# Table loads of ScalarE and the order of a turn's lists on three engines

### What does this kernel compute?

```python
# block 1 (tok), per clip: x is 750 x 128, 8 heads of 16
q, k, v = heads(x @ q_w + q_b), heads(x @ k_w + k_b), heads(x @ v_w + v_b)
q = q * mask_of_top_fifth(sum(q * q))          # 150 queries kept in each head
attn_out = softmax(q @ k.T / 4) @ v @ o_w + o_b
h1 = layernorm(x + attn_out); h2 = layernorm(h1 + relu(h1 @ f1_w + f1_b) @ f2_w + f2_b)
h = maxpool2(relu(conv3(h2 + attn_out)))       # 375 x 128
# block 2 (attn)
xn = rms(layernorm(h)); xs, z = split(xn @ W_in)
xs = silu(depthwise_conv4(xs)); dt = softplus(xs @ W_dt + b_dt)
y_ssm = (scan(xs, dt, xs @ W_B, xs @ W_C) + xs * D_param) * silu(z)
h = h + r + concat(y_ssm @ W_out, gelu(xn @ W_ffn1) @ W_ffn2) @ W_merge
# block 3 (ffn): top-1 routing of layernorm(h) over 16 experts, with a capacity
h = h + where(kept, x @ expert_w[e].T + expert_b[e], x) * p_top
```

### What was edited?

The two table loads leave the function that computes the gates and stand in ScalarE's list of the turn: the gelu table is loaded before the first relu, and the table of ln and exp after the third relu. Some steps change places in the lists of TensorE, ScalarE and VectorE. No step is added or left out.

```diff
@@ TensorE, turn @@
                 if C: project(c)
                 if Y: all_experts(c - 1, 1)
+                if A: scores(a, 1)
+                if Bb: widen(b, 0)
                 if C: c_widen(c, 0)
                 if Y: all_experts(c - 1, 2)
                 if Z: slots_step(1)
-                if A: scores(a, 1)
-                if Bb: widen(b, 0)
                 if A: scores(a, 2)
...
                 if A: scores(a, 5)
-                if Bb: narrow(b, 1)
                 if C: gram(c)
                 if Y: all_experts(c - 1, 5)
                 if Z: slots_step(1)
+                if Bb: narrow(b, 1)
                 if A: max_rows(a)
@@ ScalarE, gates @@
             def gates(c):
-                act.preload_act_table_set("gelu_and_others")
...
-                act.preload_act_table_set("natural_log_exp_and_others")
@@ ScalarE, turn @@
-                if C: c_square(c, 0)
+                if A: copy_keys(a)
...
-                if A: copy_keys(a)
+                if C: c_square(c, 0)
                 if A: copy_queries(a)
                 if C: block_scale(c, csteps)
+                if Bb: squares(b, 1)
+                if Z: slots_step(1)
                 if C: c_deviation(c, 0, csteps)
-                if Bb: squares(b, 1)
-                if Z: slots_step(1)
                 if Bb: deviation(b, 1, bsteps)
                 if C: filter_in(c)
+                if C: act.preload_act_table_set("gelu_and_others")
                 if Bb: rectify(b, 0)
                 if Z: slots_step(1)
                 if C: gates(c)
...
                 if Bb: rectify(b, 1)
                 if Bb: rectify(b, 2)
                 if Z: slots_step(1)
+                if C: act.preload_act_table_set("natural_log_exp_and_others")
                 if C: softplus(c)
                 if Z: slots_step(1)
+                if Bb: rectify(b, 3)
                 if C: states(c)
-                if Bb: rectify(b, 3)
...
+                if Bb: pool_out(b)
                 if A: copy_heads(a)
                 if A and more: copy_x(a + 1)
-                if Bb: pool_out(b)
@@ VectorE, turn @@
                 if A: means(a); copy_values(a)
+                if A: mean_out(a)
                 if A and more: copy_places(a + 1)
+                if C: c_normed(c)
+                if Z: slots_step(1)
                 if C: block_in(c)
                 if Y: add_experts(c - 1, 0)
-                if C: c_normed(c)
                 if Y: add_experts(c - 1, 1)
-                if Z: slots_step(1)
                 if A: block_queries(a)
-                if A: mean_out(a)
+                if A: spread_kept(a, 0)
                 if A: row_max(a, 0)
...
                 if C: scaled(c)
                 if Z: slots_step(1)
-                if A: spread_kept(a, 0)
+                if A: spread_kept(a, 1); spread_kept(a, 2)
                 if C: scan_out(c, csteps)
...
                 if C: c_normed3(c)
                 if Z: slots_step(1)
-                if A: spread_kept(a, 1); spread_kept(a, 2)
                 if C: route(c, csteps)
```

More of the change, by code:

```diff
@@ L1437, in turn @@
                 if Z and c > ND: copy_own(c - 1)
-                if C: c_square(c, 0)
+                if A: copy_keys(a)
                 bsteps = Steps(b, 2) if Bb else None
                 csteps = Steps(c, 3) if C else None
-                if A: copy_keys(a)
+                if C: c_square(c, 0)
                 if A: copy_queries(a)
                 if C: block_scale(c, csteps)
-                if C: c_deviation(c, 0, csteps)
                 if Bb: squares(b, 1)
                 if Z: slots_step(1)
+                if C: c_deviation(c, 0, csteps)
                 if Bb: deviation(b, 1, bsteps)
                 if C: filter_in(c)
+                if C: act.preload_act_table_set("gelu_and_others")
                 if Bb: rectify(b, 0)
```

### Where does the old version spend its time?

The page is one execution under the profiler, slowest core; times in us unless marked ns, Lnnn a source line. Parts: engine busy times, 40 slices in busy tenths (PEclk is TensorE's granted clock), DMA queues, the critical chain, the costliest instruction groups (busy, mean ns, idle before and its releaser), DMA issues.

```text
span 2649.5 us, 46758 instructions
## 1 busy us (share of the span) xinstructions
PE 2299.5 (87%) x16830; PEld 1298.6 (49%) x16830; DVE 1713.1 (65%) x3462; ACT 1249.4 (47%) x1850; POOL 1545.4 (58%) x1834
## 2 busy tenths in 40 slices
PE   9767998999889998888999999889889999897863
PEld 5434544555555554544555555555445555554542
DVE  2665666676666667666676666666666666665563
ACT  6322555444544545555444544544554445544420
POOL 2244666655655566766655555566766655540667
PEclk9868999999999999999999999999999999998987
DMA  9124411111111100111111111100111111111542
GB/s 222 48 57 126 131 42 42 42 42 42 42 42 42 42 25 23 34 40 40 40 40 40 39 39 38 34 21 20 37 37 37 37 37 37 37 32 26 125 100 56
DMA packets 139157, 134.73 MB, mean 51 GB/s; under 512 B 16829, under 2 KB 133929, under 8 KB 137190
## 3 DMA queue, kind: packets, MB, share of 16 engines
q1 hardware_dynamic: 123494, 123.43, 18.3%
q0 software_dynamic: 15616, 10.69, 1.7%
HBM read 100.91 MB, written 42.07 MB: 54 GB/s over the span
## 4 chain that ended last, share of the span: by engine, by line
PE 58%; DVE 16%; ACT 11%; issue 8%; POOL 1%; DMA 1%; DVEq 0%; ACTq 0%; POOLq 0%; SPq 0%
PE ps L1013 7%; PE ps L989 6%; PE ps L1007 5%; PE ps L980 5%; PE ps L914 4%; PE ps L926 4%; PE ps L879 4%; PE ps L945 4%; PE ps L861 3%; PE ps L894 2%; DVE nmax L1590 2%; PE ps L955 2%; PE ps L1080 2%; PE ps L852 2%; ACT L1352 2%
## 5 line engine op out<-in xcount | busy, mean ns | idle before, releaser
L768 POOL TENSOR_SCALAR pick<-kept_iota,place 125x150 f32<-125x150 f32 x1488 | 1244.1, 854 | 80.2 <-PE ps L879 65.3
L798 POOL DMA_INDIRECT slots<-rows,slot x90 | 109.6, 1218 | 777.2 <-DVE slot L1867 682.7
L1590 DVE TENSOR_REDUCE nmax<-ps 100x4 f32<-100x1500 f32 x192 | 329.5, 1716 | 92.9 <-PE ps L894 89.3
L1279 ACT ACTIVATE probt<-ps 125x1200 f32<-125x1200 f32 x192 | 224.7, 1170 | 93.1 <-PE ps L917 89.1
L989 PE MATMUL ps<-cen,f1w 128*128 128x375 f32 x512 | 210.2, 536 | 41.2 <-ACT ff L1319 29.5
L914 PE MATMUL ps<-bq,kt 32*125 32x300 f32 x1536 | 166.5, 506 | 42.1 <-ACT probt L1279 24.5
L1319 ACT ACTIVATE ff<-ps,vec 128x750 f32<-128x750 f32 x128 | 113.4, 886 | 182.6 <-PE ps L989 179.0
L894 PE MATMUL ps<-kt,bq 32*100 32x375 f32 x1536 | 176.4, 530 | 15.9 <-DVE nmax L1590 12.1
L827 POOL DMA_INDIRECT out<-pick,xc x128 | 129.6, 1012 | 72.8 <-DVE pick L1894 38.3
L998 PE MATMUL ps<-ff,f2c 128*128 128x375 f32 x512 | 171.7, 477 | 0.0
L989 PEld LDWEIGHTS ps<-cen,f1w 128*128 128x128 f32 x512 | 96.7, 204 | 146.7 <-ACT ff L1319 69.9
(11 more groups left out here) (312 smaller groups left out, 4558.5 us busy)
## 6 DMA issues: line engine op xcount, KB each, us to landing
spread<-place_scratch SPq DMA_DIRECT2D x64, 585.9 KB
spread<-place_scratch SPq DMA_DIRECT2D x64, 293.0 KB
slots<-empty SPq DMA_DIRECT2D x8, 1950.0 KB, 20.8
probt<-slots SPq DMA_DIRECT2D x16, 975.0 KB
p_xin<-in_x SPq DMA_DIRECT2D x32, 336.0 KB
xin<-in_x SPq DMA_DIRECT2D x32, 336.0 KB
out<-rows SPq DMA_DIRECT2D x32, 187.5 KB
out<-pick,xc POOLq DMA_INDIRECT x128, 3.8
```

Source lines behind the costliest of these rows:

```text
L768: last = pool.tensor_scalar(pick[:, c, KTOP * h:KTOP * h + KTOP], kept_iota[0:LC, :], place[:, c, h:h + 1], None, ALU.is_equal)
L1279: act.activation(probt[:, c, :, :], ps[0:LC, 0:NP, 0:PQ], ACT.Exp).then_inc(sA["prob_ready"], 1)
L1590: dve.tensor_reduce(nmax[:, n, m, :], ps[0:QC, 0:NP, 0:LH], AX.X, ALU.max, negate=True)\
```

### What were the times without the change?

| | before |
|---|---|
| median of three runs | 2649.73 us (2646.63 to 2650.91) |
| profiled execution, time / span | 2651.21 us / 2649.5 us |
| mean granted TensorE clock | 0.939 of full speed |
| TensorE products busy | 2299.5 us, 87% |
| VectorE busy | 1713.1 us, 65% |
| GpSimd busy | 1545.4 us, 58% |
| ScalarE busy | 1249.4 us, 47% |
| chain of work that ended last | PE 58%, DVE 16%, ACT 11%, issue 8% |

### What was expected?

The prediction took TensorE, busy for 87% of the span, to set the pace. From 2650 us it took 80 us for the loads and added 19 us for the narrowing product: 2589, say 2590 us, range 2568 to 2624.

### What happened to the run time?

New time over old: 0.9694, so faster.

| | before | after |
|---|---|---|
| median | 2650.32 us (2646.63 to 2651.52, 4 runs) | 2568.76 us (2566.66 to 2570.09, 4 runs) |
| ratio | | 0.9694, 95% interval 0.9677 to 0.9711 |
| profiled execution, time / span | 2651.21 / 2649.5 us | 2569.20 / 2567.5 us |
| mean granted TensorE clock | 0.939 | 0.954 |

What follows compares the result with a forecast made beforehand.

Steps and rivals of the forecast that it cites:

- The prediction's turn of about 74 us: Middle of the run: a turn of about 74 us leaves TensorE only a few idle stretches.
- The gelu load goes into ScalarE's wait and costs nothing there: Ahead of the first relu: the 1.28 us load moves into ScalarE's 3.62 us without work, at no cost there.
- The second load goes where ScalarE waits: Behind the second and third relu: the 1.28 us load goes where ScalarE waits for TensorE.
- 80 us for the loads: Both table loads: about 2.5 us of the 2 x 1.28 us back in each of 32 turns, 80 us.
- the waits of 1.78 and 1.47 us: TensorE's waits for the first gelu and later a relu tile, each following a 1.28 us load with ScalarE otherwise idle.
- a short wait for the normed tile: TensorE's new order: the price of putting scores and the relu's product ahead of the gelu product; no size given.
- 19 us charged for the later narrowing product: Second narrowing product behind gram products: ends about 1.5 us later, ScalarE's passes hit the maxima copy; 0.6 us a turn.
- VectorE's mask pass fits into its wait: Ahead of the first row maximum: a pass of about 1 us fits the 1.62 us wait if its copy landed.
- the strongest way to the other side: Mask pass late, row maximum and normed tile 2 us back: about 2656 us; chance of slower 0.08.

### Why was the prediction right in direction and short by a quarter?

**The cause of the gain.** Forecast were 2590 us, with 2568 to 2624 as the range; 2568.76 us were measured, less than 1 us inside its lower end: the direction and the load's part were foreseen, that the range held is luck. Moving the two table loads off the stretch where TensorE waits for ScalarE is the main cause: with the loads moved alone the kernel took 2590.34 us, 60 of the 81.6 us; with the lists reordered alone it took 2657.7 us, 0.3% more than before. The loads are still made and still take 1.28 us each. The lists add their 21 us only on top of the moved loads; at the full clock the turn goes from 69.30 to 68.57 us by them, 0.73 us or 22 us over 30 turns.

**Two parts, waits and clock.** Over 30 turns from the second to the last but one the mean turn fell from 72.53 us ((2432.17 - 256.24) / 30) to 69.69 us ((2349.70 - 258.99) / 30), 2.84 us or 85 us in all; the turns begin 2.75 us later in the run after, which gives about 3 us back. (The prediction's turn of about 74 us was one of the longest.) Free of clock falls the turn is 70.52 us before (measured with TensorE's waits at the maxima filled with idle products) and 68.57 us after: 1.95 us a turn, 58 us, are waits. What is left, 0.89 us a turn or 27 us, is the clock that falls less often. The first number comes from a kernel with extra products, so the split is good to a few tenths of a us a turn, not better. The clock itself lost 83.7 us in these turns before and 34.1 us after, more than the 27 us, since a fall does not always lengthen the turn by what it loses. Of waits and clock, the prediction's sum had only the waits.

**The gelu load goes into ScalarE's wait and costs nothing there.** Right. Putting this load alone back cost 1.23 us in a turn at the full clock, and 39 us in all. Nearly all of that is the load; 26 of 30 turns then hold a fall of the clock instead of 12, but that adds only about 0.3 us to the mean turn.

**The second load goes where ScalarE waits.** Wrong as worded. It starts 0.01 us after the third relu and softplus starts at its end; no wait hides it, and it is on the chain that ends last. ScalarE's wait, 1.99 us, is ahead of the third relu. The load gains because TensorE now gets the second and third relu earlier and has work meanwhile. No run put this load alone back. By estimate it is worth about 0.8 us a turn: with both loads back the usual turn, with one fall, was 72.20 us, and with the gelu load alone back it was 71.36 us. With the lists as before, the delay returned as a wait of 1.51 us for the fourth relu (0.16 us before); the changed list puts that relu ahead of two copies, and 0.50 us is left.

**80 us for the loads.** Over-sized, and for an incomplete reason; that the whole change brought 81.6 us is chance. At the full clock the loads alone shorten the turn from 70.52 to 69.30 us, 1.22 us (37 us over 30 turns) and not 2.5 us; the rest of their 60 us is the clock, by subtraction. The prediction read the waits of 1.78 and 1.47 us as the prize. It named a short wait for the normed tile but gave it no price, and did not ask what else TensorE would wait for next: after, the waits for VectorE's maxima and normed tile are 0.38, 0.67 and 0.52 us.

**19 us charged for the later narrowing product.** This step failed, in size and in sign. The prediction let ScalarE's two passes on that product run into the copy of the maxima, which the next scores need. They end as the maxima arrive, so the wait for the copy is 0.51 us as before. Put back to its old place, the product makes the kernel 1.95%, about 52 us, slower, and not 19 us faster. With the two waits behind it filled with products whose results are unused, that old place gives 68.59 us a turn without a fall, where the changed kernel has 68.57 us: the effect is the clock, which the prediction's sum did not contain. The other moves of the lists together cost 30 us on top of the moved loads (ratio 0.9889 with them, 0.9775 without), also a term that the sum lacked.

**VectorE's mask pass fits into its wait.** Right: 0.64 of the 1.62 us of that wait was left, and the strongest way to the other side, a late mask pass that delays the maxima, did not come about.

**The clock and the load.** Before, the clock went to half behind waits of only 0.81 and 0.51 us in 26 of 30 turns. The Trainium skill, "TensorE: Matmul & The Clock Gate", section "A second HAM failure mode: psum-queue depth-cycling", tells of a bf16 kernel in which frequent micro-idles between groups of products made the clock oscillate between half and full. The traces agree with it, for products mostly in f32. A load took 1.28 us in every turn; the activation ahead ends 0.01 us before it, and the next starts 0.02 us behind it where there is no wait. The Trainium skill, "ScalarE: Activation LUTs", section "What ACT_TABLE_LOAD costs", gives about 1.28 us for a load and 2.66 us in all with a drain. The traces agree with the first; the drain is not seen here, and the measurement decides.

### What carries over to other kernels?

Put a table load where its engine waits for the engine that sets the pace, and then look for the step that takes over the delay: here the next relu, which had to move too. Where TensorE paces the kernel, list its waits together with the granted clock of the us behind them: a short wait whose neighbour is a fall of the clock costs more than its length, and the order of independent products ahead of it can decide whether the fall comes. Filling such a wait with products whose results nobody reads is a quick test of how much the clock takes, and in one kernel here it was a gain of 3.1% by itself, in the other 1.1%.

### What did the runs show of the hardware that was not expected?

- In the kernel with the loads moved and all lists changed, the same products with nearly the same waits gave half clock for 6.8 us of each turn, or full clock in most turns, by one place in the list: 71.73 us against 68.57 us a turn. What decides it is open. Neither the kind of product directly ahead of the two waits (gram products, 32 rows deep, or narrowing products, 128 rows deep) nor the length of the waits sorts the kernels by itself; among those with the gram products ahead, the falls grow with the first wait:

| kernel | directly ahead | the two waits, us | turns of 30 with a fall at them |
|---|---|---|---|
| before | gram | 0.81, 0.51 | 26 |
| loads alone moved | gram | 0.57, 0.51 | 0 |
| lists alone changed | narrowing | 1.03, 0.73 | 29 |
| after | narrowing | 1.30, 0.51 | 8 |
| after, gelu load back | narrowing | 1.51, 0.51 | 13 |
| after, narrowing product back | gram | 1.09, 0.51 | 30 |

- Extra work made the kernel faster: six more products of 128x128x128 a turn took the kernel before from 2656.39 to 2627.21 us, and the changed kernel with the product back from a ratio of 0.9889 to 0.9578.
- The falls follow a regular pattern within a kernel (in the kernel after, shortest turns of 68.57 us alternate with groups of 70.24 and 71.8 us), and one kernel, the one with only the loads moved, ran between 2570.66 and 2593.42 us with its mean clock between 0.961 and 0.951. What makes one execution fall more often than the next was not tried, and the trace of that kernel is of its fastest execution.
